# Rolling up the loop that adds expert results to the output, with a drain ahead of its waits

## The chip, the cores and the metric

The kernel runs on one core of one Trainium2 chip. The metric is the device time of one execution in microseconds (us), with its inputs and its output in the chip's memory. The kernel before takes 2498.74 us, the median of 3 runs (2498.49 to 2501.49).

## The reference

One layer of a graph network: 6250 nodes of 256 features, and 106,250 edges (src, dst).

```python
xn = layernorm(x)
x = x + gnn(xn, edges) + mix(xn)      # two graph convolutions; linear attention, 8 heads
f = layernorm(x)
vals, idx = top_k(f @ Wg + bg + bias, 2)         # two of 8 experts for each node
h = relu(f @ W1[e] + b1[e])                      # 256 -> 512
y = h @ W2[e] + b2[e]                            # 512 -> 256
x = x + sum over the two experts of softmax(vals) * y
```

The change is in the last line: where each expert result, weighted, is added to its node's row of the output.

## The kernel before

The program has three stages that follow each other. The first builds the graph's adjacency in blocks and runs the first graph convolution. The second runs the second convolution, computes the gate, writes the sum so far (x and the two branches) to the output, and files each node's normalised row, twice, into a table in memory (`rows_dram`) that is sorted by expert; this filing is `scatter`, two indirect DMAs from GpSimd (POOL) for each tile of 128 nodes. The third stage, the one of the change, works on that table in 56 blocks of 256 rows (`NBLK` is 56), two buffers deep (`par` is the block's number modulo 2):

- SyncE (`load5`, L661 and on) loads block b from `rows_dram`.
- TensorE (PE) transposes it (`turned5`, L2139), multiplies by W1 (`up5`, L2154) and W2 (`down5`, L2168). Its order is `up5(b+1)`, `turned5(b+2)`, `down5(b)`.
- ScalarE (ACT) copies the transposed block (`turn5`, L1770), applies ReLU (`relu5`, L1778), and scales the result by the gate's weight into the buffer `yg[par]` (`gate5`, L1788), which raises `s_yg`.
- VectorE (DVE) splits the hidden values in two halves of precision (`split5`, L1527 and L1529), and takes the result out of PSUM (`leave5`, L1539 to L1544). Before it writes the row numbers `to[par]`, `leave5` waits until the output DMAs of block b-2, which read the same buffers, have landed (`s_sum[par]`).
- POOL (`returned`, L853) adds `yg[par]` to the output: two indirect DMAs with an add in memory (L862), 128 rows each, which raise `s_sum[par]` by 16 each when they have landed. Rows past the end of the output are left out, so the last few blocks, which are empty, move nothing.

`returned` has to keep two blocks apart that may add to the same node. Two blocks of one expert can't, so a table `clearI`, filled on DVE, says how many landings of the other parity's DMAs each block must see: those of block b-1 where the expert changes, those of b-3 where it doesn't. POOL reads the number into a register (`value_load`, L855) and waits for it. All 56 blocks are written out; the blocks from 4 on have a one-column add into `clear` behind this wait, ahead of the DMAs, and wait for `s_yg` last.

POOL has a helper `wait(s, n)` (L745) that `scatter` and the weights' loop use: `pool.drain()` (L747), the wait (L748), and a one-column add into `pwait` (L749). `pool.wait_ge` alone is the wait without the two.

Of the kernel before, what the change touches and what calls it, by code (L numbers as in the profile page):

```python
# [21 lines left out]
ALU, ACT, AX = mybir.AluOpType, mybir.ActivationFunctionType, mybir.AxisListType  # L22
RADD = bass.bass_isa.ReduceOp.add

P = 128
# [25 lines left out]
NBLK = (2 * N + EXPERTS * (BLK - 1)) // BLK  # L51
# [9 lines left out]
def gps_layer(nc, io):  # L61
    ctx = ExitStack()
    with ctx:
        ctx.enter_context(nc.allow_non_contiguous_dma(reason="bias columns"))

        def sb(name, shape, dt=F32):
            return ctx.enter_context(nc.sbuf_tensor(name, shape, dt))

        def sem(name):
            return ctx.enter_context(nc.semaphore(name))  # L70
# [90 lines left out]
        ones = sb("ones", [P, P])  # L161
# [20 lines left out]
        zrow = sb("zrow", [P, 1])  # L182
        flag = sb("flag", [P, 1], I32)
        pwait = sb("pwait", [P, 1])
        clear = sb("clear", [P, NBLK])
        offs = sb("offs", [P, 1])
        rstd = sb("rstd", [P, 1])
        small = sb("small", [P, 64])
# [182 lines left out]
        rowI, expI, padI, needI, clearI = spt.i32(NBLK), spt.i32(NBLK), spt.i32(8), spt.i32(NBLK), spt.i32(NBLK)  # L371
# [148 lines left out]
        s_yg = sem("s_yg")  # L520
        s_sum = [sem(f"s_sum{i}") for i in range(2)]
# [157 lines left out]
        def _(pool):  # L679
# [65 lines left out]
            def wait(s, n):  # L745

                pool.drain()  # L747
                pool.wait_ge(s, n)  # L748
                nc.gpsimd.tensor_tensor(pwait[:, 0:1], ones[:, 0:1], ones[:, 0:1], ALU.add)  # L749
# [101 lines left out]
                           w_dram[2:EXPERTS, :, :].rearrange("e p c -> p e c")).then_inc(s_we, 16)  # L851

            def returned(b, par):  # L853
                if b >= 4:
                    n = pool.value_load(clearI[0:1, b:b + 1], min_val=32, max_val=16 * NBLK)  # L855
                    pool.wait_ge(s_sum[1 - par], n)
                    nc.gpsimd.tensor_tensor(clear[:, b:b + 1], ones[:, 0:1], ones[:, 0:1], ALU.add)
                elif b:
                    pool.wait_ge(s_sum[1 - par], 32 * ((b + 1) // 2))
                pool.wait_ge(s_yg, b + 3)  # L860
                for j in range(2):
                    pool.indirect_dma_start(  # L862
                        out=io["out"], out_offset=bass.IndirectOffsetOnAxis(ap=to[par][:, j:j + 1], axis=0),
                        in_=yg[par][:, j, :], in_offset=None, bounds_check=N - 1, oob_is_err=False,
                        compute_op=ALU.add).then_inc(s_sum[par], 16)

            pool.wait_ge(s_x2, 16 * T)
            for b in range(NBLK):
                returned(b, b % 2)
            for i in range(2):  # L870
                pool.wait_ge(s_sum[i], 16 * NBLK)

# [1337 lines left out]
```

## Time and profile before

| | us |
|---|---|
| median of 3 runs | 2498.74 |
| the profiled execution | 2498.49 |
| its span in the trace | 2496.9 |
| the third stage: first output DMA to the end of the span | 2176.56 to 2496.9 |

Times in the trace count from the start of the span. The engines' queues are PE, PEld (weight loads), DVE, ACT, POOL and SP; a q behind a name (POOLq) is the engine's own sequencer, which handles registers, branches and drains. "Idle before" is how long the engine stood still ahead of an instruction, with what ended it. On POOL an instruction's start can be recorded while the one ahead of it still runs: it then stands in line, and its duration contains that.

### The profile page before, as it was taken

The page shows a single profiled execution, that of the slowest core. Times are in us where ns is not written, and L with a number is a line of the kernel's source. Part 1 is how long each engine was busy: PE and PEld are TensorE (multiplying, and loading weights), DVE is VectorE, ACT ScalarE, POOL GpSimd, SP SyncE. Part 2 cuts the span into 40 slices and gives each one's busy share as a digit, 9 for nine tenths or more (in the row PEclk, how much of TensorE's full clock was granted, in tenths as well). Part 3 has the DMA queues.
Part 4 walks back from the last instruction along what each step waited for, and adds up shares of the span by engine and source line. Part 5 has one row for each costly group of instructions (what it writes and reads, how often), then busy time and mean ns, then how long its engine had stood idle before and what let it go on. Part 6 is the DMA issues. An engine that isn't in the chain of part 4 may idle for free.

```text
span 2496.9 us, 53050 instructions
## 1 busy us (share of the span) xinstructions
PE 2178.9 (87%) x15108; PEld 1348.5 (54%) x15109; DVE 1599.3 (64%) x4782; ACT 1179.6 (47%) x2382; POOL 370.7 (15%) x431
## 2 busy tenths in 40 slices
PE   2655656599999999999899997999999997499997
PEld 1444444355655555555455553444444443389996
DVE  6999998688888888888232232344444445255554
ACT  2444443255555555555444443344444443266664
POOL 1000000100000000000111011121121212166665
PEclk9555566799999999999899998999999999699999
DMA  2111111022222222222221113555555553555563
GB/s 77 39 33 37 38 35 32 27 116 115 111 115 118 108 117 117 109 116 118 80 80 65 48 52 119 199 182 203 191 196 200 183 204 124 174 93 93 86 94 49
DMA packets 125110, 268.02 MB, mean 107 GB/s; under 512 B 30350, under 2 KB 78527, under 8 KB 122867
## 3 DMA queue, kind: packets, MB, share of 16 engines
q1 hardware_dynamic: 99043, 215.95, 24.7%
q0 software_dynamic: 26000, 51.27, 9.0%
q8 instruction: 31, 0.51, 0.1%
q14 instruction: 36, 0.29, 0.0%
HBM read 137.14 MB, written 131.87 MB: 108 GB/s over the span
## 4 chain that ended last, share of the span: by engine, by line
PE 64%; issue 15%; DVE 10%; DVEq 5%; POOLq 2%; POOL 1%; SPq 1%; DMA 1%; ACT 1%; ACTq 0%
PE bank L1959 42%; PE bank L1950 6%; PE bank L2154 6%; PE bank L2168 5%; POOLq L747 2%; DVE big L1002 2%; DVEq L1017 1%; DVE big L992 1%; DVEq L988 1%; DVEq L1001 1%; DVE big L999 1%; PE bank L2139 1%; DVE R L977 1%; PE bank L1967 1%; DVE R L970 0%
## 5 line engine op out<-in xcount | busy, mean ns | idle before, releaser
L1959 PE MATMUL bank<-RW,big 128*128 128x512 f16 (+1 forms) x4900 | 1180.5, 380 | 0.0
L1959 PEld LDWEIGHTS bank<-RW,big 128*128 128x128 f16 x4900 | 443.9, 98 | 396.4 <-issue 3.8
L1651 ACT ACTIVATE big<-bank 128x512 f16<-128x512 f32 (+1 forms) x640 | 372.0, 581 | 335.3 <-PE bank L1950 335.1
L1149 DVE TENSOR_TENSOR big<-iotaB,keys 128x512 f16<-128x512 f16 x1300 | 452.3, 418 | 7.9 <-issue 7.8
L1950 PE MATMUL bank<-big 128*128 128x128 f16 x2560 | 248.3, 219 | 12.0 <-DVE big L1149 11.8
L1950 PEld LDWEIGHTS bank<-big 128*128 128x128 f16 x2560 | 191.0, 98 | 123.8 <-DVE big L1149 12.5
L862 POOL DMA_INDIRECT out_dram<-big x112 | 178.7, 1595 | 146.2 <-ACT big L1788 108.8
L1778 ACT ACTIVATE big<-bank,b1A,iscA 128x256 f32<-128x256 f32 x224 | 114.1, 560 | 100.2 <-PE bank L2154 98.0
L2154 PE MATMUL bank<-big,RW 128*128 128x256 f16 x1344 | 157.6, 275 | 0.0
L2168 PE MATMUL bank<-RW,big 128*128 x1344 | 156.0, 273 | 0.3 <-DVE big L1529 0.2
L2154 PEld LDWEIGHTS bank<-big,RW 128*128 x1344 | 132.4, 99 | 16.3
L2168 PEld LDWEIGHTS bank<-RW,big 128*128 128x128 f16 x1344 | 129.0, 98 | 15.0 <-issue 0.9
L2100 PE MATMUL bank<-big 128*128 128x512 f16 x588 | 134.9, 379 | 0.0
L749 POOL TENSOR_TENSOR pwait<-ones 128x1 f32<-128x1 f32 x80 | 22.8, 285 | 700.2 <-DVE big L1275 440.4
L1825 PE MATMUL bank<-big 128*128 128x50 f16 x980 | 47.3, 213 | 90.7 <-DVE big L986 89.9
L1835 PE MATMUL bank<-big 128*128 128x100 f16 x980 | 81.2, 267 | 38.0 <-issue 36.7
L808 POOL DMA_DIRECT2D big<-in_L_ffn_W_dram x8 | 6.4, 800 | 724.2 <-DVE R L1202 721.3
L1835 PEld LDWEIGHTS bank<-big 128*128 128x128 f16 x980 | 73.0, 132 | 68.4 <-issue 68.3
L1413 DVE TENSOR_TENSOR big<-big 128x512 f16<-128x512 f32 (+1 forms) x56 | 34.9, 625 | 111.4 <-ACT big L1748 111.4
L2087 PE MATMUL bank<-big,RW 128*128 128x512 f32 (+1 forms) x224 | 97.1, 557 | 9.0 <-DMA big<-xT_dram 5.9
L840 POOL DMA_INDIRECT rows_dram<-big x98 | 96.7, 987 | 22.9 <-issue 22.9
L2089 PE MATMUL bank<-R,RW 128*128 (+2 forms) x224 | 95.6, 550 | 0.0
(372 smaller groups left out, 2859.5 us busy)
## 6 DMA issues: line engine op xcount, KB each, us to landing
big<-a_dram SPq DMA_DIRECT2D x49, 832.0 KB
big<-a_dram SPq DMA_DIRECT2D x49, 768.0 KB, 4.5
a_dram<-big SPq DMA_DIRECT2D x49, 640.0 KB, 3.0
a_dram<-big SPq DMA_DIRECT2D x49, 512.0 KB, 2.6
a_dram<-big SPq DMA_DIRECT2D x49, 448.0 KB, 2.5
big<-rows_dram SPq DMA_DIRECT2D x56, 265.0 KB
big<-in_x_dram SPq DMA_DIRECT2D x96, 128.0 KB, 2.1
big<-in_L_ffn_W_dram POOLq DMA_DIRECT2D x16, 512.0 KB, 4.6
```

The costliest lines, as they stand in the source:

```text
L840: pool.indirect_dma_start(out=rows_dram, out_offset=bass.IndirectOffsetOnAxis(ap=slot2[par][0:rows, k:k + 1], axis=0), in_=xrow[par].bitca ...
L862: pool.indirect_dma_start(out=io["out"], out_offset=bass.IndirectOffsetOnAxis(ap=to[par][:, j:j + 1], axis=0), in_=yg[par][:, j, :], in_of ...
L1149: last = v.tensor_tensor(out[q].rearrange("p b (m k) -> p b m k", k=2), inturn(iotaB[:, :], QB, P // 2), twice(kd[:, q * QB:(q + 1) * QB, ...
L1651: a.activation(Ab[q][:, 0:n], banks[BB(q)][:, 0:n], ACT.Copy).then_inc(s_ab, 1)
L1778: last = a.activation(h32[par][:, f * BLK:(f + 1) * BLK], banks[2 * par + f // 2][:, (f % 2) * BLK:(f % 2 + 1) * BLK], ACT.Relu, bias=b1A[ ...
L1835: last = mm(banks[2 + par][:, 0:2 * U], R1[par][:, c * P:(c + 1) * P], V[t % 3][:, c * 2 * U:(c + 1) * 2 * U], start=(c == 0), stop=(c == ...
L1950: last = mm(banks[BB(q)][:, o * P:(o + 1) * P], OU[q][:, c, :], OT[q][:, c, :], start=(not own or c == 1), stop=(not own or c == QB - 1))
L1959: last = mm(bank[:, :], blk(q, c), src, start=(u == 0), stop=(u == T))
L2087: mm(o, W0s[:, k, f * P:(f + 1) * P], xv[:, :, k, :], start=(k == 0), stop=False)
L2100: mm(o[:, :], hp[:, f, i * P:(i + 1) * P], WcP[wp][:, f, :], start=(f == 0 and n2 == 0), stop=False)
L2154: last = mm(o, w1(e, wp, k, f), xt5[par][:, 2 * xp + k, :], start=(n == 0), stop=(n == 5))
L2168: last = mm(banks[6 + par][:, j * D:(j + 1) * D], hp[par][:, f * BLK + j * P:f * BLK + (j + 1) * P], w2(e, wp, f), start=(n == 0), stop=(n ...
```

## The change

```diff
-        clear = sb("clear", [P, NBLK])
...
             def returned(b, par):
-                if b >= 4:
-                    n = pool.value_load(clearI[0:1, b:b + 1], min_val=32, max_val=16 * NBLK)
-                    pool.wait_ge(s_sum[1 - par], n)
-                    nc.gpsimd.tensor_tensor(clear[:, b:b + 1], ones[:, 0:1], ones[:, 0:1], ALU.add)
+                static = isinstance(b, int)
+                wait(s_yg, b + 3)
+                if not static:
+                    n = pool.value_load(clearI[0:1, bass.ds(b, 1)], min_val=32, max_val=16 * NBLK)
+                    wait(s_sum[1 - par], n)
                 elif b:
-                    pool.wait_ge(s_sum[1 - par], 32 * ((b + 1) // 2))
-                pool.wait_ge(s_yg, b + 3)
+                    wait(s_sum[1 - par], 32 * ((b + 1) // 2))
                 for j in range(2):
                     pool.indirect_dma_start(
...
             pool.wait_ge(s_x2, 16 * T)
-            for b in range(NBLK):
+            for b in range(4):
                 returned(b, b % 2)
+            with pool.Fori(2, NBLK // 2) as k:
+                for par in range(2):
+                    returned(2 * k + par, par)
```

The helper that is now called, word for word:

```python
def wait(s, n):
    pool.drain()
    pool.wait_ge(s, n)
    nc.gpsimd.tensor_tensor(pwait[:, 0:1], ones[:, 0:1], ones[:, 0:1], ALU.add)
```

So four things change on POOL, and nothing on another engine. The blocks from 4 on are a loop of 26 turns with two blocks each. The wait for `s_yg` comes first and the one for `s_sum` second. The number for `s_sum` is read between the two. And each wait is now the helper's: a drain ahead of it and a small add behind it, two of each for every block but the first, which has one.

POOL's program before, in the third stage, from the first block on (a drain has no row of its own in this listing; drains stand where L747 is called):

```order
L862 DMA out_dram<-big 6250x256 [waits s_yg,s_x2]
L862 DMA out_dram<-big 6250x256
L862 DMA out_dram<-big 6250x256 [waits s_yg,s_sum0]
L862 DMA out_dram<-big 6250x256
L862 DMA out_dram<-big 6250x256 [waits s_yg,s_sum1]
L862 DMA out_dram<-big 6250x256
L862 DMA out_dram<-big 6250x256 [waits s_yg,s_sum0]
L862 DMA out_dram<-big 6250x256
L855 TENSOR_LOAD big
L855 ISA x2
L857 TENSOR_TENSOR clear<-ones 128x1 [waits s_sum1]
L862 DMA out_dram<-big 6250x256 [waits s_yg]
```

These are the four blocks 0 to 3, and the start of block 4, whose five rows are repeated for each block up to 55. The same place in the changed program, whose line numbers are one lower (L748 is the helper's add, L861 the output DMA):

```order
L748 TENSOR_TENSOR pwait<-ones 128x1 [waits s_yg]
L748 TENSOR_TENSOR pwait<-ones 128x1 [waits s_sum0]
L861 DMA out_dram<-big 6250x256 x2
L869 UNCONDITIONAL_BRANCH
L747 ISA
L748 TENSOR_TENSOR pwait<-ones 128x1 [waits s_yg]
L856 ISA
L856 TENSOR_LOAD big
L856 ISA x2
L748 TENSOR_TENSOR pwait<-ones 128x1 [waits s_sum1]
L861 DMA out_dram<-big 6250x256 x2
L747 REGISTER_ALU
```

The first three rows are block 3; behind the branch stands the first block of a turn. The load of the number has moved from ahead of the waits to between them.

## Rows read from the trace of the kernel before

**Rows 1.** Busy by stage: stretch, length, engines' busy us, PE clock, DMA share, GB/s.
```profile
2204.00:2473.00 269.00, 268.91 (x2648) 243.02 (x2646) 158.55 (x336) 181.94 (x378) 173.54 (x144) 1.00 0.58 90
2473.00:2497.00 24.00, 6.99 (x63) 5.67 (x60) 5.45 (x12) 4.64 (x10) 13.45 (x11) 0.74 0.03 1
```

**Rows 2.** Timeline of PE, 2264 to 2270: start, duration, what.
```profile
2264.42 2.78 PE L2168 MATMUL bank<-RW,big 128*128 x24
...
2270.11 2.78 PE L2168 MATMUL bank<-RW,big 128*128 x24
```

**Rows 3.** Timeline of POOL, DVE and ACT in the middle of the third stage.
```profile
2262.28 1.56 POOL L862 DMA_INDIRECT out_dram<-big  x1 [2.09 <-ACT big L1788]
...
2267.89 1.56 POOL L862 DMA_INDIRECT out_dram<-big  x1 [1.33 <-ACT big L1788]
2268.32 0.17 DVE L1539 TENSOR_SCALAR big<-big 128x2 int32 x1 [1.80 <-DMA out_dram<-big]
...
2271.96 0.91 ACT L1788 ACTIVATE big<-big 128x256 f32<-128x256 f32 x2
...
2273.65 1.56 POOL L862 DMA_INDIRECT out_dram<-big  x1 [2.08 <-ACT big L1788]
2273.71 0.17 DVE L1539 TENSOR_SCALAR big<-big 128x2 int32 x1 [1.40 <-DMA out_dram<-big]
```

**Rows 4.** POOL's drains (source L747): count, ns min/median/max, first and last start.
```profile
L747 POOLq DRAIN  x80: 1383/4325/9846, 1191.4 to 2114.6; - x80
```

**Rows 5.** The same, 1553 to 1564.
```profile
L747 POOLq DRAIN  x1: 9846/9846/9846, 1553.5 to 1553.5; - x1
```

**Rows 6.** DMA issues, 1553 to 1564: KB each, us from issue to landing.
```profile
RW<-w_dram POOLq DMA_DIRECT2D x1, 1024.0 KB, 9.8
```

**Rows 7.** POOL's timeline, 1553 to 1564.
```profile
1553.43 0.54 POOL L831 DMA_DIRECT2D RW<-w_dram  x1 [4.85 <-DMA RW<-w_dram]
```

**Rows 8.** The last drain of `scatter`, source L747, 2114 to 2119.
```profile
L747 POOLq DRAIN  x1: 4207/4207/4207, 2114.6 to 2114.6; - x1
```

**Rows 9.** POOL's timeline around that drain.
```profile
2116.11 0.96 POOL L840 DMA_INDIRECT rows_dram<-big  x1 [0.30 <-issue]
2118.89 0.19 POOL L749 TENSOR_TENSOR pwait<-ones 128x1 f32<-128x1 f32 x1 [1.82 <-DVE big L1275]
2119.74 1.60 POOL L840 DMA_INDIRECT rows_dram<-big  x1 [0.67 <-issue]
```

**Rows 10.** Source L855, the load of the number, 2262 to 2264.
```profile
L855 POOLq TENSOR_LOAD <-big x1: 287/287/287, 2262.6 to 2262.6; - x1
L855 POOLq FUSED_REGOPS  x1: 147/147/147, 2262.9 to 2262.9; - x1
L855 POOLq SEQ_ASSERT  x1: 18/18/18, 2263.1 to 2263.1; - x1
```

**Rows 11.** POOL's timeline: first output DMAs of blocks 0 to 2.
```profile
2176.56 1.65 POOL L862 DMA_INDIRECT out_dram<-big  x1 [52.42 <-ACT big L1788]
...
2183.24 1.55 POOL L862 DMA_INDIRECT out_dram<-big  x1 [3.00 <-DMA out_dram<-big]
...
2189.79 1.55 POOL L862 DMA_INDIRECT out_dram<-big  x1 [3.08 <-DMA out_dram<-big]
```

**Rows 12.** POOL's and DVE's timeline at the end, blocks 53 to 55.
```profile
2477.37 1.56 POOL L862 DMA_INDIRECT out_dram<-big  x1 [0.16 <-issue]
...
2482.07 0.17 DVE L1539 TENSOR_SCALAR big<-big 128x2 int32<-128x2 f32 x1 [3.04 <-DMA out_dram<-big]
...
2484.99 1.56 POOL L862 DMA_INDIRECT out_dram<-big  x1 [0.16 <-issue]
2486.85 1.56 POOL L862 DMA_INDIRECT out_dram<-big  x1 [0.30 <-issue]
```

**Rows 13.** POOL's instructions at the program's end (L63), by source.
```profile
L63 POOLq DRAIN  x1: 6842/6842/6842, 2489.8 to 2489.8; - x1
```

**Rows 14.** Busy by stage, in the first stage; columns as in Rows 1.
```profile
160.00:200.00 40.00, 21.23 (x222) 17.03 (x221) 37.45 (x70) 16.52 (x56) 0.00 (x0) 0.59 0.12 31
```

## The prediction

> **What bounds the kernel now.** I read the stages first. From 2204 to 2473 us, the body of the third stage, PE is busy 268.9 of 269.0 us at the full clock (2.4 GHz), while POOL shows 173.5 [rows 1]. The timeline of PE then gives the step of this stage: `down5` starts at 2264.42 and again at 2270.11, so a block takes 5.69 us [rows 2]. PE sets it, and whatever POOL does costs nothing as long as POOL gets through a block in less than that.
>
> Next I read how POOL spends a block. Its first output DMAs start at 2262.28, 2267.89 and 2273.65, ended by ACT's `gate5` (the idle time in brackets, 1.3 to 2.1 us): POOL waits for the gate, not the gate for POOL [rows 3]. The same rows show how long a block's adds into the output take. DVE starts `leave5` when the DMAs of two blocks before have landed. From the first output DMA at 2267.89 to DVE at 2273.71 are 5.82 us, and from 2262.28 to 2268.32 are 6.04 us. This landing is thus as long as a whole block. Today it is hidden: POOL starts the next block's DMAs while this block's are on their way, and only DVE, two buffers later, waits for them.
>
> Third, what a drain on POOL does, since that is what the change adds most of. There are 80 of them in the trace, all of the helper, with a median of 4.3 us [rows 4]. One can be compared with a landing to the tenth: the load of weights issued at 1553.43 us is listed with 9.8 us to landing, so it landed at 1563.2, and the drain right behind it runs from 1553.5 for 9.85 us, to 1563.4 [rows 5 to 7]. The DMA instruction itself had taken 0.54 us. The last drain of `scatter` says the same of indirect DMAs: it ends at 2114.6 + 4.21 = 2118.8, where the DMA instruction ahead of it had ended at 2117.07 [rows 8, 9]. So a drain on POOL waits until POOL's own DMAs have landed, and its sequencer goes no further meanwhile.
>
> **The change part by part.** *The drain ahead of the wait for `s_yg`.* It stands right behind the previous block's two DMAs. By the rows above it ends when they have landed, about 5.8 us after the first of them started. That alone is over the 5.69 us of PE's block. Behind it on POOL is queued all that the next block needs, and nothing of it can start early any more. POOL's adds and PE's block were side by side; now POOL becomes a chain of landing, overhead, landing.
>
> *What follows the drain.* The first add starts 0.1 us after it (2118.8 to 2118.89), and the gate is done by then, since `leave5` and `gate5` can be one block ahead. Then the number: its three steps run from 2262.6 to 2263.1, 0.5 us, and today they stand beside a running DMA [rows 10]; with the new register sum ahead of them I take 0.6. The second drain finds nothing outstanding; the trace has no such drain, and I take 0.15 us for it and the start of the second add. From an add to the DMA behind it that isn't yet queued are 0.85 us (2118.89 to 2119.74) [rows 9]. Together 0.1 + 0.6 + 0.15 + 0.85 = 1.7 us. A block of the loop costs 5.8 + 1.7 = 7.5 us. A block written out (1 to 3) has no number but the add itself (0.2), so 1.3 us behind a landing; the trace has these landings plus 0.75 as steps of 6.68 and 6.55 us [rows 11], so they become some 7.2.
>
> The bounds of a block of the loop: not below 6.55 us, which is what a block costs today where POOL waits for the landing before it with neither drain nor add [rows 11]. Not above 9.1 us: 6.04 for the landing, 1.7, and for the second drain the shortest of the 80, 1.38 us, which waited for something [rows 4]. I take 7.5, by rows 3 and 9, which are the same instructions.
>
> *The wait for `s_sum` and its order.* The drain has already seen every landing, so the number no longer matters and the second wait is over when it is reached. The saving by `clearI` within an expert is lost; it is in the 7.5.
>
> *The loop.* Its branch stands behind the second block's DMAs and runs while the drain would wait anyway: nothing. The 26 turns replace 52 blocks of code; no idle time of POOL in the third stage is put down to code, so nothing there either.
>
> *The end.* The last four blocks are empty, and their landing is shorter: block 53's DMAs start at 2477.37 and DVE goes on at 2482.07, 4.7 us [rows 12]. They cost 4.7 + 1.7 = 6.4 us each instead of 3.8. Against this stands a gain. After the last DMA (2486.85) the program's closing drain takes 6.84 us, from 2489.8 [rows 13], after the waits for every output DMA have passed. It is the first drain since `scatter`, with 115 DMAs behind it (112 output DMAs, two of `scatter`, one load of weights). I read it as the price of retiring them, 0.06 us each. With a drain for every two DMAs it shrinks to 0.15: minus 6.7 us. If the reading is wrong, the 6.7 stay.
>
> **The sum.** Before, from block 0's first DMA to block 55's: 2484.99 - 2176.56 = 308.4 us [rows 11, 12]. After: 3 steps of 7.2, 49 of 7.5, 3 of 6.4, which is 21.6 + 367.5 + 19.2 = 408.3. The difference is +99.9; the first block's helper adds 0.1; the closing drain gives back 6.7. That is +93.3 on the profiled execution's 2498.5 us, or 2591.8. The median of the runs is 0.25 us above that execution, so I predict 2592 us.
>
> One rule of the Trainium skill speaks against this. "VectorE: DVE Perf Modes", § The DRAIN you can't avoid, says that the drains found on all five engines beside VectorE's own are a constant of some 12 ns. By that rule the two drains would cost nothing (the first rival below). POOL's 80 drains, at 1.4 to 9.8 us, don't agree [rows 4]. Another rule there would make the landing shorter: "DMA: Bandwidth & Descriptors", § Anatomy of one DMA, has about 2.0 us plus bytes over 436 GB/s for a DMA from GpSimd, an estimated 2.3 us for 128 KB, so 4.2 from the first DMA's start to the second's landing, steps of 5.9 and 2507 us for the kernel (a further case of the second rival). Rows 3 show 5.8.
>
> **The rivals.** *The drain does not wait for the landing of these DMAs (not slower).* Place: the first drain of each block. If it only waits for the DMA instruction to end, a block on POOL is 1.9 us to the second DMA, 1.6 for it, 1.7 behind it: 5.2 us, under PE's 5.69, and the waits for `s_sum` are as today. PE then still sets the body. The end gets 4 us longer (three steps of 3.8 us become 5.2) and 1 us comes from the last block's longer way from the gate; the closing drain gives back up to 6.7. That makes 2497 us. The point from which it decides: a POOL block under 5.69 us. For it: the case rests on `scatter` and the weights, not on these DMAs. Against it: it is the same helper, and rows 5 to 9 are plain.
>
> *The landing gets shorter once POOL waits for it.* Today block loads and the next block's adds share the DMA engines with it. If it fell to the 4.7 us of the empty blocks, a step would be 6.4: 21.6 + 52 × 6.4 = 354.4, +46 - 6.7 = 2538 us. Against it: blocks 0 to 2, alone on POOL's queue, land in 5.8 to 5.9 us too (steps of 6.68 and 6.55 less 0.75).
>
> *PE's clock falls.* PE will stand still 1.8 of 7.5 us. In the first stage, where PE is busy 21.2 of 40 us, the granted clock is 0.59, between the two levels [rows 14]. At 1.2 GHz PE's block would be up to 11.4 us, twice 5.69; then PE would be busy without a gap, as it was when it had the full clock. I expect at most a spell now and then, which the slack behind POOL's 7.5 us absorbs. Held for the whole stage it would be 52 × (11.4 - 7.5) = 203 us more, 2795; a quarter of it would be about 2643.
>
> **How the numbers follow.** The forecast gets 0.82; the cheap drain 0.05; the shorter landing 0.07; the clock 0.06. The forecast's own bounds are 6.55 to 9.1 us a step, 2545 to 2670 us; the upper end rests on a drain that waited for work, so I stop at 2635. A range of 2545 to 2635 leaves out the cheap drain, the full shorter landing and the clock, 0.18 together. From no change (within 0.2%, 5 us, the least that a measurement can tell here) only the cheap drain is near: same 0.03, faster 0.02, slower 0.95.
>
> **What would show it.** In the changed profile: drains of L747 in the third stage of some 5 us, ending 5.8 us after a block's first output DMA; these DMAs 7.5 us apart; PE at about three quarters busy with one gap a block; DVE no longer waiting for an output DMA but for ACT or PE; POOL's output DMAs taking most of the chain that ended last; and a closing drain under 0.5 us. Wrong would be: DMAs 5.7 us apart (the drain is cheap), drains under 4 us (the landing shrank), or a granted clock well under 1 in the body. If the closing drain still takes 6.8 us, that step alone has failed and the time is 7 us higher.

## The result and the profile after

The changed kernel takes 2609.67 us, the median of 4 runs (2607.94 to 2609.93). The kernel before took 2500.11 beside it (median of 4, 2498.49 to 2501.7). The ratio is 1.0441, 95% interval 1.0429 to 1.0454. That is 110 us slower, 17.7 us above the forecast of 2592 and inside its range. The profiled execution has a span of 2606.2 us, against 2496.9.

The kernel after by stage first: the body of the third stage is longer now, so the stretch is 2204 to 2550. The columns are those of rows 1.

```profile
2204.00:2550.00 346.00, 280.28 (x2449) 236.29 (x2450) 136.48 (x307) 168.33 (x350) 173.29 (x176) 0.93 0.42 66
```

PE is busy 280.3 of 346 us, where it was busy 268.9 of 269 [rows 1]. The work of a block is the same; what has come in is idle time (and, for a part, a lower clock: 0.93 in this row; more on that below). POOL's 173 us are half of the stretch, and that is the trap of this view: half busy looks like slack. A drain isn't counted as busy, so the view can't show that POOL's sequencer now stands still for most of the rest.

The timeline of the kernel after shows one block (start, duration, instruction, and in brackets the idle time before it with what ended it). The line numbers are one or two higher or lower than in rows 3: L861 is the output DMA, L748 the helper's add, L1529 and L1531 are `split5`, L1541 is the first line of `leave5` and L1546 its last, L2170 is `down5`, L1790 is `gate5`.

```profile
2304.02 0.17 DVE L1541 TENSOR_SCALAR big<-big 128x2 int32 x1 [4.67 <-DMA out_dram<-big]
2304.15 0.19 POOL L748 TENSOR_TENSOR pwait<-ones 128x1 f32<-128x1 f32 x1 [2.60 <-issue]
...
2304.91 0.19 POOL L748 TENSOR_TENSOR pwait<-ones 128x1 f32<-128x1 f32 x1 [0.57 <-issue]
...
2305.52 0.69 DVE L1531 TENSOR_TENSOR big<-big 128x512 f16<-128x512 f32 x1
2305.64 2.00 POOL L861 DMA_INDIRECT out_dram<-big  x1 [0.53 <-issue]
2306.12 0.42 DVE L1529 CAST big<-big 128x512 f16<-128x512 f32 x1
...
2307.47 4.07 PE L2170 MATMUL bank<-RW,big 128*128 x24 [2.08 <-DVE big L1531]
2307.95 1.56 POOL L861 DMA_INDIRECT out_dram<-big  x1 [0.30 <-issue]
...
2312.07 0.19 POOL L748 TENSOR_TENSOR pwait<-ones 128x1 f32<-128x1 f32 x1 [2.57 <-issue]
...
2313.51 0.69 DVE L1531 TENSOR_TENSOR big<-big 128x512 f16<-128x512 f32 x1
2313.58 2.05 POOL L861 DMA_INDIRECT out_dram<-big  x1 [0.56 <-issue]
```

The block's first output DMA starts at 2305.64, the next block's at 2313.58: a step of 7.94 us, where PE's block took 5.69 [rows 2]. Over the blocks 10 to 50 the median is 7.92. The drains by source, in the same block and over the whole kernel (count, ns min/median/max, first and last start):

```profile
L746 POOLq DRAIN  x2: 53/2848/5642, 2304.8 to 2306.3; - x2
...
L746 POOLq DRAIN  x191: 52/4278/27413, 1190.4 to 2600.0; - x191
```

There are two in the block, one of 53 ns and one of 5.64 us. The long one starts at 2306.3 and ends at 2311.94, 6.3 us after the first output DMA started; the helper's add stands at 2312.07, right behind it. This is the chain "landing, overhead, landing" of the prediction. Of the 191 drains, 80 are the old ones [rows 4] and 111 are new (two for each of 55 blocks, one for block 0).

Who waits for whom, from the waits of the kernel after, 2204 to 2570 (us in total, times, longest):

```profile
DVE big L1541 <- DMA out_dram<-big: 211.9, 46, 4.8
ACT big L1790 <- DVE big L1546: 179.5, 46, 4.1
POOL pwait L748 <- issue: 141.4, 92, 2.6
PEld bank L2170 <- issue: 78.1, 46, 2.3
PE bank L2170 <- DVE big L1531: 70.4, 46, 2.2
```

This is the closed circle. POOL's DMAs land late; DVE, which must not overwrite the row numbers that they read, stands 4.6 us a block (211.9 / 46) where it stood 1.4 and 1.8 [rows 3]. `leave5` comes late, `gate5` and `split5` behind it, and PE gets its one gap a block ahead of `down5`, 2.08 us in the rows above and 1.5 on average (70.4 / 46). Read alone, the row of PE would send a reader to `split5`. It is the last link, not the cause. POOL's own waits are put down to "issue", since a drain leaves no semaphore that would name it.

The end of the program. The last block's output DMAs, from POOL's timeline:

```profile
2600.89 1.56 POOL L861 DMA_INDIRECT out_dram<-big  x1 [0.53 <-issue]
2602.75 1.56 POOL L861 DMA_INDIRECT out_dram<-big  x1 [0.31 <-issue]
```

And the closing drain, by source:

```profile
L63 POOLq DRAIN  x1: 213/213/213, 2605.7 to 2605.7; - x1
```

The closing drain has gone from 6.84 us [rows 13] to 0.21. The bill of the trace: block 0's first DMA starts at 2172.96 now and block 55's at 2600.89, so 427.9 us instead of 308.4 [rows 11, 12], +119.5. The closing drain gives back 6.6. The stage began 3.6 us earlier in this execution. 119.5 - 6.6 - 3.6 = 109.3, and the spans differ by 109.3. The 3.6 us are not the change's doing: the change edits nothing ahead of the stage, and in the traces of the other kernels below the stage begins between 2172.7 and 2175.8.

### The profile page after: what moved, and what is told of

Its sections match the earlier page's. It is cut to its first block, busy times and chain, and to the rows that moved or that the text cites. A ratio compares the mean times of both kernels' runs of the same rounds, so it can differ in the third digit from the quotient of the medians.

```text
span 2606.2 us, 53400 instructions
## 1 busy us (share of the span) xinstructions
PE 2209.1 (85%) x15108; PEld 1357.2 (52%) x15109; DVE 1590.2 (61%) x4782; ACT 1179.6 (45%) x2382; POOL 390.6 (15%) x491
## 4 chain that ended last, share of the span: by engine, by line
PE 50%; issue 22%; DVE 9%; POOLq 9%; POOL 4%; DVEq 4%; DMA 1%; ACT 1%; SPq 0%; ACTq 0%
PE bank L1961 41%; POOLq L746 8%; PE bank L1952 6%; POOL out_dram L861 3%; DVE big L1004 2%; DVEq L1019 1%; DVE big L994 1%; DVEq L990 1%; DVE big L1001 1%; DVEq L1003 1%; DVE R L979 1%; POOL pwait L748 1%; POOLq L856 1%; PE bank L1969 1%; DVE R L972 0%
## 5 line engine op out<-in xcount | busy, mean ns | idle before, releaser
L1961 PEld LDWEIGHTS bank<-RW,big 128*128 128x128 f16 x4900 | 444.2, 98 | 396.7 <-issue 4.4
L2170 PE MATMUL bank<-RW,big 128*128 x1344 | 183.3, 300 | 76.3 <-DVE big L1531 76.3
L861 POOL DMA_INDIRECT out_dram<-big x112 | 198.5, 1772 | 47.6 <-issue 47.6
L2170 PEld LDWEIGHTS bank<-RW,big 128*128 128x128 f16 x1344 | 139.0, 107 | 112.3 <-issue 84.6
L748 POOL TENSOR_TENSOR pwait<-ones 128x1 f32<-128x1 f32 x191 | 44.4, 233 | 912.9 <-DVE big L1277 440.3
L1541 DVE TENSOR_SCALAR big<-big 128x2 int32 (+1 forms) x56 | 9.5, 169 | 243.2 <-DMA out_dram<-big 243.1
L1790 ACT ACTIVATE big<-big 128x256 f32<-128x256 f32 x112 | 50.8, 501 | 203.2 <-DVE big L1546 203.2
```

The source lines that it names most:

```text
L861: pool.indirect_dma_start(out=io["out"], out_offset=bass.IndirectOffsetOnAxis(ap=to[par][:, j:j + 1], axis=0), in_=yg[par][:, j, :], in_of ...
L1961: last = mm(bank[:, :], blk(q, c), src, start=(u == 0), stop=(u == T))
L2170: last = mm(banks[6 + par][:, j * D:(j + 1) * D], hp[par][:, f * BLK + j * P:f * BLK + (j + 1) * P], w2(e, wp, f), start=(n == 0), stop=(n ...
```

## The experiments

My theory after the result: the first drain of a block makes the whole loss, since it waits until the landing; each us between landing and next DMA costs 49 us and more; and the part that I had too small is the landing, because of something that DVE does to POOL. The rivals: the loop, the order of the waits or the adds cost something themselves; the second drain costs; PE's clock costs. Where no other kernel is named, an edit stands against the kernel before. The experiments ran on other chips than the changed kernel; on these the kernel before takes 2496.38 to 2500.24 us, so a difference from the changed kernel's time is known to some 4 us.

### Everything but the drains

```diff
+            def plain(s, n, out):
+                pool.wait_ge(s, n)
+                nc.gpsimd.tensor_tensor(out, ones[:, 0:1], ones[:, 0:1], ALU.add)
...
-                wait(s_yg, b + 3)
+                plain(s_yg, b + 3, col(clear, b))
-                    wait(s_sum[1 - par], n)
+                    plain(s_sum[1 - par], n, col(clear2, b))
```

(against the changed kernel; `col` gives column b, whether b is a number or a register)

> The changed kernel (loop, order of the waits, number read between them, two adds) without any drain in the blocks: each wait is a plain wait with an add into a column of its own. Theory (a drain on POOL holds it until its own DMAs have landed, and this alone makes the step): POOL's block falls under PE's 5.69 us, PE sets the body again, output DMAs 5.7 us apart, closing drain back at about 6.9 us, time 2497 to 2506 us. Rival (the loop, the new order or the number between the waits cost most of it): the time stays within 20 us of the changed kernel's 2610.

Measured: 2498.39 us (10 runs, 2495.82 to 2503.63) against 2496.38; the ratio is 1.001 (1.0 to 1.0021). Three of POOL's output DMAs in this kernel's timeline:

```profile
2266.11 1.56 POOL L870 DMA_INDIRECT out_dram<-big  x1 [0.54 <-issue]
2267.97 1.75 POOL L870 DMA_INDIRECT out_dram<-big  x1 [0.31 <-issue]
...
2271.95 1.70 POOL L870 DMA_INDIRECT out_dram<-big  x1 [0.52 <-issue]
```

The window of rows 1, with the same columns:

```profile
2204.00:2473.00 269.00, 268.64 (x2640) 242.30 (x2638) 150.41 (x334) 182.25 (x378) 177.00 (x192) 1.00 0.57 90
```

The closing drain, by source:

```profile
L63 POOLq DRAIN  x1: 6837/6837/6837, 2488.9 to 2488.9; - x1
```

PE is busy without a gap, and the closing drain is back. So the loop with its branch, the late load of the number, the other order of the waits and two adds a block cost at most 0.2% together. Some of these DMAs take 1.70 to 1.82 us instead of 1.56, at no cost: POOL has slack here. That will matter below.

### One drain a block, alone

```diff
             def returned(b, par):
+                if b:
+                    pool.drain()
```

> The kernel before, all 56 blocks written out, order of waits as before, with one thing added: a drain ahead of every block from 1 on. Theory: landing 6.2 us, then number, wait, add and DMA 1.4 us, so steps of 7.6 us, closing drain 0.2 us, time 2590 to 2600 us; most of the loss comes from this one instruction. Rival (loop and order matter most): 2500 to 2520 us.

Measured: 2576.9 us (4 runs), ratio 1.0325 (1.0308 to 1.0342). One instruction a block brings 81 us (2576.9 - 2496.38) of the 110 that the whole change brings. The last rows of POOL in two blocks:

```profile
2304.74 1.58 POOL L864 DMA_INDIRECT out_dram<-big  x1 [0.55 <-issue]
2306.62 1.62 POOL L864 DMA_INDIRECT out_dram<-big  x1 [0.30 <-issue]
2311.18 0.19 POOL L859 TENSOR_TENSOR clear<-ones 128x1 f32<-128x1 f32 x1 [2.94 <-DMA out_dram<-big]
2311.93 1.56 POOL L864 DMA_INDIRECT out_dram<-big  x1 [0.55 <-issue]
```

The step is 7.2 us: in the median a drain that ends 5.85 us after the first DMA, and 1.39 from there to the next (the number in this kernel stands ahead of a single add). It is 13 to 23 us less than I expected, because the landing is 5.85 here and I had carried over the 6.2 of the changed kernel. So the landing is not fixed: something in the changed kernel makes it longer.

### The second drain taken out

```diff
-                    wait(s_sum[1 - par], n)
+                    plain(s_sum[1 - par], n, col(clear2, b))
```

(against the changed kernel)

> The changed kernel without its second drain of each block (the first one, ahead of the gate's wait, stays). Theory (a drain with nothing outstanding costs what it shows, 0.05 us, and some 0.05 around it): 3 to 8 us less than the changed kernel, 2602 to 2607 us. Rival (the second drain also empties the queue and holds back the DMA's issue): 15 to 30 us less.

Measured: 2609.38 us (4 runs, 2604.79 to 2612.61), ratio 1.0455 (1.0437 to 1.0472), the same as the changed kernel. The step's median is 7.90 against 7.92. A second drain that finds nothing outstanding costs less than can be told here; my 3 to 8 us were too much. Its 53 ns, 52 times, would be under 3 us.

### The number loaded ahead of the first wait

```diff
                 static = isinstance(b, int)
-                wait(s_yg, b + 3)
                 if not static:
                     n = pool.value_load(clearI[0:1, bass.ds(b, 1)], min_val=32, max_val=16 * NBLK)
+                wait(s_yg, b + 3)
+                if not static:
                     wait(s_sum[1 - par], n)
```

(against the changed kernel)

> The changed kernel with the number read ahead of the first drain, where it stands beside the running DMAs. Theory (POOL is one serial chain: landing, then overhead, so each tenth behind the landing counts for every block): the 0.5 us of the number less 0.1 that the first add then shows, 0.4 to 0.5 us from each of 52 steps, 2585 to 2592 us. Rival (the step is set by PE at its lower clock or by DVE and ACT, not by POOL): no more than 5 us less.

Measured: 2572.68 us (4 runs), ratio 1.0307 (1.0289 to 1.0324), 37 us less than the changed kernel. The load now runs while the DMAs are on their way. The timeline of one block, POOL and DVE (lines one higher than in the changed kernel):

```profile
2303.05 0.19 POOL L748 TENSOR_TENSOR pwait<-ones 128x1 f32<-128x1 f32 x1 [0.15 <-issue]
2303.66 0.42 DVE L1530 CAST big<-big 128x512 f16<-128x512 f32 x1
...
2303.79 1.72 POOL L862 DMA_INDIRECT out_dram<-big  x1 [0.55 <-issue]
...
2304.76 0.47 DVE L1530 CAST big<-big 128x512 f16<-128x512 f32 x1
...
2310.99 1.65 POOL L862 DMA_INDIRECT out_dram<-big  x1 [0.54 <-issue]
```

The second add starts 0.15 us behind the first instead of 0.57, which is the number's 0.42 us. From the drain's end to the next DMA are 1.24 us in the median, instead of 1.66. That makes 0.42 × 49 = 21 us of the 37, as expected. The time is 12 us under my range all the same: the other 0.32 us a block come from the landing (5.94 instead of 6.26), where I had expected nothing. The first output DMA takes 1.68 us in the median, not 2.03; in the rows above a copy lies across its start, with 0.29 us left (2303.66 + 0.42 - 2303.79). Moving POOL's DMA by 0.4 us against DVE has made it shorter. That was the hint for the next experiments.

### DVE's copy in another form, after and before

`split5` rounds f32 to f16 with a copy (L1529, CAST in the trace). The next edit has the same value worked out with two operands, once in the changed kernel, once in the kernel before:

```diff
-                    v.tensor_copy(hhi[par][:, sl], h32[par][:, sl])
+                    v.tensor_tensor(hhi[par][:, sl], h32[par][:, sl], h32[par][:, sl], ALU.max)
```

> The changed kernel with one VectorE operation in another form: the copy of 128x512 hidden values from f32 to f16 in split5 (0.42 us, two a block) is written as max(x, x) of two f32 operands, with the same result. In the changed kernel one of these copies falls inside a block's first output DMA, which takes 2.03 us on POOL instead of 1.56, and the landing comes 0.45 us later than predicted. Theory (the copy keeps POOL from the memory while it runs, a two-operand form doesn't): first output DMA back to 1.56 us, drain over 5.8 us after it, steps of 7.45 us, 2584 to 2592 us, although VectorE has more to do. Rival (the first DMA is longer because of what it follows on POOL, or because of PE's or the DMA queues' work at that moment): it stays at 2.0 us and the time within 5 us of the changed kernel.

> Control: the kernel before with the same VectorE copy written as max(x, x). PE sets the body and VectorE waits 1.4 to 1.8 us a block, 0.5 us more work a block is covered: within 3 us of the kernel before by both theories.

Measured: in the changed kernel 2598.6 us (4 runs, 2597.49 to 2599.86), ratio 1.04 (1.0384 to 1.0416) to the kernel before, 11 us less than the changed kernel; in the kernel before 2497.56 (10 runs), ratio 1.0003 (0.9994 to 1.0013). The new form costs DVE 0.27 us more each and is free where PE sets the pace. POOL and DVE in one block of the changed kernel with this edit, from the timeline:

```profile
2303.51 1.56 POOL L861 DMA_INDIRECT out_dram<-big  x1 [0.53 <-issue]
...
2303.65 0.69 DVE L1531 TENSOR_TENSOR big<-big 128x512 f16<-128x512 f32 x1
...
2304.26 0.69 DVE L1529 TENSOR_TENSOR big<-big 128x512 f16<-128x512 f32 x1
...
2305.02 0.69 DVE L1531 TENSOR_TENSOR big<-big 128x512 f16<-128x512 f32 x1
...
2305.38 1.77 POOL L861 DMA_INDIRECT out_dram<-big  x1 [0.31 <-issue]
```

The first DMA is back at 1.56 us although two of DVE's instructions start 0.14 and 0.75 us into it. But the second DMA, 1.56 in the changed kernel, takes 1.77: the subtraction L1531 was already running when it started (2305.02, 0.36 us before 2305.38). The landing becomes 6.00. The time is above my range, and the edit gave half of what I expected. I had blamed the copy's form, and that is not what made the first DMA short: the longer instruction also moved the first L1531, which runs across the first DMA's start in the changed kernel (2305.52 against 2305.64) and starts behind it here. The kernel before with the same edit has no copy left in `split5`, and an output DMA that starts under the new form takes 2.02 us there:

```profile
2319.45 0.69 DVE L1527 TENSOR_TENSOR big<-big 128x512 f16<-128x512 f32 x1 [0.72 <-ACT big L1778]
2319.56 2.02 POOL L862 DMA_INDIRECT out_dram<-big  x1 [0.31 <-issue]
```

### DVE's split cut to one column

```diff
-                    v.tensor_copy(hhi[par][:, sl], h32[par][:, sl])
+                    one = slice(h * 2 * BLK, h * 2 * BLK + 1)
+                    v.tensor_copy(hhi[par][:, one], h32[par][:, one])
```

(against the changed kernel; the subtraction behind it is cut the same way. This kernel leaves out most of the split of the hidden values.)

> The changed kernel with split5's four VectorE operations a block cut to one column each, so that the two halves of the hidden values are not computed (the output is not the layer's). Nothing of VectorE of more than 0.2 us then runs beside POOL's output DMAs, except leave5's 0.75 us ahead of them. Theory (POOL's output DMAs are stretched only by VectorE operations that run at that moment): both DMAs at 1.56 us, the drain over 5.7 us after the first one's start, behind it 1.7 us, steps of 7.4 us, 2578 to 2588 us. Rival (the DMAs are slower because they are alone on POOL's queue behind a drain, or because of the block loads): first or second DMA still at 1.8 us or more, or the landing still 6.0 us or later, time over 2595 us.

Measured: 2585.02 us (4 runs, 2583.38 to 2586.26), ratio 1.0338 (1.0321 to 1.0355). POOL's timeline in one block:

```profile
2300.29 1.56 POOL L861 DMA_INDIRECT out_dram<-big  x1 [0.53 <-issue]
2302.15 1.56 POOL L861 DMA_INDIRECT out_dram<-big  x1 [0.31 <-issue]
...
2307.74 1.56 POOL L861 DMA_INDIRECT out_dram<-big  x1 [0.56 <-issue]
```

The drain behind these two DMAs, by source:

```profile
L746 POOLq DRAIN  x1: 5145/5145/5145, 2300.9 to 2300.9; - x1
```

With the split out of the way both DMAs take 1.56 us, the drain ends 5.8 us after the first one's start (2300.9 + 5.1 = 2306.0), and the step is 7.45 us. That is the prediction's own sum, 5.8 + 1.7.

### A few drains, where nothing waits for them

The closing drain had cost 6.84 us for 115 DMAs behind it, and 0.21 for two. If the price is per DMA, a drain now and then in the middle, under PE's work, should take it away without making POOL the bound.

```diff
             def returned(b, par):
+                if b in (11, 21, 31, 41, 50):
+                    pool.drain()
```

and a second kernel with `if b in (25, 50)`.

> The kernel before with a drain ahead of blocks 11, 21, 31, 41 and 50 only. Theory (a drain retires the finished DMAs at 0.06 us each, the closing drain of 6.84 us is 115 of them, and a single late block of POOL is covered by two buffers): each drain costs POOL some 2.8 us (landing, and 20 to 22 DMAs retired) that PE doesn't see, the closing drain falls to 0.8 us for the last 12 DMAs, and the time is 4 to 6 us under the kernel before. Rival (the closing drain is a fixed cost of the program's end, or the late blocks reach PE): no gain, or up to 8 us slower.

> The kernel before with a drain ahead of blocks 25 and 50 only. The same theory: each of the two has about 50 DMAs to retire, 3 us, and with the landing holds POOL some 4.5 us longer than a block of PE, more than the slack of 2.7 us between VectorE's result and ScalarE's use of it: PE loses 1 to 2 us at each, the closing drain is 0.8 us, the time 1 to 5 us under the kernel before, and not better than with five drains. Rival (fixed cost of the end): closing drain still near 6.8 us, time as before or slower.

Measured: five drains 2491.93 us (9 runs, 2490.06 to 2493.92) against 2497.24 (25 runs), ratio 0.9972 (0.9962 to 0.9982); two drains 2493.52 (11 runs), ratio 0.9981 (0.9972 to 0.999). The five drains of the first kernel, by source:

```profile
L855 POOLq DRAIN  x5: 5429/6147/6412, 2232.3 to 2453.7; - x5
```

Its closing drain, by source:

```profile
L63 POOLq DRAIN  x1: 1032/1032/1032, 2488.0 to 2488.0; - x1
```

And its window of rows 1:

```profile
2204.00:2473.00 269.00, 268.76 (x2646) 242.84 (x2644) 156.81 (x335) 182.14 (x380) 171.58 (x144) 1.00 0.56 90
```

A drain of 6.1 us costs nothing here: PE is busy 268.76 of 269 us. POOL falls behind by part of a block and catches up, and PE goes on meanwhile. The closing drain is at 1.03 us with 12 DMAs behind it. Both kernels beat the one before, and the one with five drains by 5.3 us. The same instruction that costs 81 us when each block has one brings 5 when there are five.

With two drains, each has 50 or 53 DMAs behind it:

```profile
L855 POOLq DRAIN  x2: 7417/7540/7664, 2313.2 to 2455.4; - x2
```

Each ends 2.1 to 2.2 us after the last landing. I had expected each to cost PE 1 to 2 us; PE is busy 268.44 of 269 us in this kernel, so most of that did not come.

## Why the prediction was right, and where a term was off

**What bounds.** Right. PE set the pace before, and the first drain of a block makes POOL's serial chain the bound.

**What a drain waits for.** Right, for these DMAs as for the weights [rows 5 to 7]. In the changed kernel each drain of the body ends 0.12 to 0.13 us after the last landing of the two DMAs before it. This rejects the cheap drain (2497 us). By the rule of the Trainium skill that I had weighed ("VectorE: DVE Perf Modes", § The DRAIN you can't avoid, a constant 12 ns on all five engines, given there for the drains of a program's preamble and postamble), the one-drain kernel would have been no slower; it was 3.25% slower, and even the drain with nothing outstanding takes 52 ns here.

**What follows the drain.** Right: 1.7 us were predicted, the median is 1.66. The cut kernel has 1.67 as well. The second drain had 0.15 us in it with the start of the add, and measured 0.053 alone.

**The landing.** This is the term that was mis-sized. I took 5.8 us from rows 3 and "the same instructions"; in the changed kernel it is 6.26. The instructions were the same, but not their neighbours. The first output DMA instruction takes 2.03 us instead of 1.56, since POOL's chain and DVE's work have locked into a phase in which DVE's first subtraction of the block (L1531) starts 0.06 to 0.12 us before it, in each of the blocks 10 to 49, and has 0.57 to 0.63 us left. The DMA instruction then ends 1.43 us after the subtraction: 2305.52 + 0.69 = 2306.21, and 2305.64 + 2.00 = 2307.64; in the next block 2314.20 and 2315.63. The second copy, which starts 0.49 to 0.54 us into this DMA and was my suspect, is not the cause. In the kernel before, block 2's first DMA, at 2189.79, took 1.55 us [rows 11] with a copy 0.49 us into it, and block 6's took 1.91 with no copy inside, but with the subtraction (L1529 there) across its start:

```profile
2190.28 0.42 DVE L1527 CAST big<-big 128x512 f16<-128x512 f32 x1
...
2212.37 0.69 DVE L1529 TENSOR_TENSOR big<-big 128x512 f16<-128x512 f32 x1
...
2212.58 1.91 POOL L862 DMA_INDIRECT out_dram<-big  x1 [1.36 <-ACT big L1788]
```

In that kernel such a DMA was the exception (1.56 us in the median), and where one did take longer, there or in the run without drains, nobody waited. The shape of it: 0.46 us × 49 = 22.5, less 0.04 × 49 = 2 for the shorter chain behind the drain. The trace has 386.3 us for the 49 steps where I had 367.5, +18.8. It was not the second rival: the landing did not shrink to 4.7. That it hangs on DVE's split and where it falls, and not on the loop or the second drain, is shown by the kernels that kept these two and moved it: 5.94 with the number first, 6.00 with the other form of the copy, 5.78 with the split cut.

**The three written-out blocks and the three empty ones.** 22.06 us against 21.6 (2172.96 to 2195.02), and 19.55 against 19.2 (2581.34 to 2600.89). Right to half a us.

**The end.** Right. The closing drain shrank by 6.6 us; 6.7 were predicted from 0.06 us for each of 115 DMAs. That it grows with their number is shown by 1.03 us for 12 and 0.21 for two; these are 0.09 and 0.1 us each, so 0.06 is no fixed price.

**The loop and the order.** Right: nothing that can be told from no change.

**The sum.** The steps took 19.6 us more than forecast, and 3.6 went off because this execution's stage began early: 16.0 more in the span. The time of the execution, 2608.27, stands 2.1 us above its span where it stood 1.6 before (+0.5), and the median stands 1.4 us above the execution where I had 0.25 (+1.2). Together 17.7, the whole distance from 2592 to 2609.67.

**PE's clock.** The rival of 2643 us and more did not come true, but its first step did: the granted clock is 0.93 in the body after, where it was 1.00 [rows 1], so part of it ran at 1.2 GHz. Ahead of these spells PE stood still once in nearly every block, for 2.0 us in the median. As foreseen, the slack took it up. The kernel with the split cut ran at 1.00, and its step is shorter by 0.47 us, which its landing explains alone (5.78 instead of 6.26), so the clock cost the changed kernel nothing that can be told. The four kernels with steps of 7.2 to 7.7 us show 1.00; the two with 7.9 show 0.93 and 0.94.

**What I said the profile would show, and it doesn't.** "DVE no longer waiting for an output DMA but for ACT or PE" was wrong. DVE waits for it more than ever, 4.6 us a block, since DVE is two buffers ahead of POOL and runs into POOL's late landings before anything else. I had followed POOL's chain and not asked where the engines that are now faster than it pile up. The time does not depend on it, but someone who judged the change by that sign would have been misled. Two smaller signs missed as well. Of the chain that ended last, 2200 to 2606 us, POOL's output DMAs have 15.6%, the helper's drains 32.5%, and "issue" 40.4%. And PE is busy 81% of the body (280.3 of 346 us), not three quarters, since the spells at the lower clock stretch its work.

**Left open.** That the subtraction holds the DMA, and not something that goes with it, is read from the times of both in all the traces; no kernel moved the subtraction alone. Why POOL's chain and DVE settle with it just ahead of the DMA isn't shown either. A kernel with the loop but with the old order and without the adds wasn't tried.

## What to carry to other kernels

A drain on POOL is a wait for everything that POOL's own DMAs still have on their way, and a step that had overlapped with the next becomes serial: before adding one, look up the landing time of the DMAs ahead of it and compare landing plus overhead with the block time of the engine that sets the pace. Where the landing is over the block time, one drain a block costs the difference every block; a drain every ten blocks cost nothing here, and it took off what the closing drain would charge. And when an engine becomes the bound, its durations from the old trace are lower bounds at best, since delays that were hidden there now count: look for rows of the same instruction that are longer than the median, and ask which neighbour was already running when they started. The 1.91 us at 2212.58 stood in the trace before.

## What the runs showed of the hardware that I had not expected

**A DVE instruction that is already running holds up POOL's DMA instruction.** An output DMA takes 1.56 us on POOL. Where an instruction of `split5` had been running for 0.06 us or more at its start, and had 0.15 us or more left, it takes 1.42 to 1.46 us beyond that instruction's end. This holds in all 309 such cases with a subtraction or the two-operand form, in ten of the eleven traces, and in all 90 with the copy. Whether a further copy starts inside the DMA changes nothing (134 of the 309 have one). This agrees with the Trainium skill ("SBUF — State Buffer", § SBUF: two separate sides), by which some DVE instructions and GpSimd share a pair of ports that only one can hold, for its whole instruction, and a GpSimd that is shut out can't write its DMA's descriptors. The example there is a copy; here the two-operand subtraction does the same. The other half of that rule, that GpSimd holds the pair for its whole instruction when it comes first, shows only in part: a copy that starts 0.03 to 0.1 us into an undisturbed DMA takes 0.43 us and leaves the DMA at 1.56 (39 cases), while one that starts 0.59 to 0.84 us into it is itself longer, 0.70 down to 0.45 us instead of 0.42, and ends 1.28 to 1.32 us after the DMA's start. A copy 1.10 to 1.24 us into a DMA can lengthen it a second way, to 1.74 us at most where nothing of the split ran at its start, as in the run without drains.

**The price of many DMAs behind a drain.** How long after the last landing a drain ends grows with the number of DMAs since the last one: 0.12 to 0.13 us for two, 0.86 for 20, 1.07 for 25, 2.1 to 2.2 for 50 and 53. The closing drain, which starts after all have landed, has 0.21 us for two, 1.03 for 12 and 6.84 for 115. All of it can be had under cover, as the kernel with five drains shows.
